# Storing query and key parts once and spreading them on load, in a transformer layer with two routed expert blocks

## The chip, the cores and the metric

One core of a Trainium2 chip runs the whole program in one launch. The metric is device time in microseconds: the median of three runs. TensorE is called PE, VectorE DVE, ScalarE ACT, GpSimd POOL, and SyncE SP; SP issues nearly all transfers.

## What is computed

The layer takes x of 4 x 1024 tokens with 128 features, in float32:

```python
x = x + 0.5 * ffn(layernorm(x))
x = x + attn(layernorm(x))
x = x + 0.5 * ffn(layernorm(x))
```

`ffn` sends each token to one of 8 experts (the largest of 8 gate logits), runs 128 -> 512 -> GELU -> 128 with biases and scales the result by the gate's softmax score. `attn` is causal attention with 16 heads of 8 dimensions. Its two linear layers have LoRA terms:

```python
def lora_linear(x, w, b, la, lb):
    return x @ w.T + b + LORA_SCALE * (x @ la.T @ lb.T)
qkv = lora_linear(x, w_attn, b_attn, la_attn, lb_attn)
...
att = softmax(where(causal, q @ k.T / sqrt(8), -inf))
return lora_linear(att @ v, w_proj, b_proj, la_proj, lb_proj)
```

A row of softmax sums to one, so a constant added to every v comes out of the attention unchanged.

## The kernel before, in words

Each engine has one program, written out in order; semaphores join them. The order on each engine is the order of its program, and a wait holds up all that is behind it.

**Start and first expert block.** SP (from L936) loads x, the weights, a copy of x into the DRAM tensor `rows_d`, then the small inputs of attention: six weight loads, eight `b_qkv` loads (L965, 16 partitions of three values each), `bv_all` (the value bias spread over 128 partitions, L966) and `bp_all` (L967). Behind these, in `store_rows` (L969), it stores the normalised rows and gate scores to `rows_d` (L975) once DVE has written the scores (L1170). POOL's `moe` (L1040) then waits for the token list (L1225) and for that store, and gathers 32 tiles of 128 tokens (L1048). PE, ACT and DVE make 39 visits to experts (`experts`); POOL scatters the results to `x2_d` (L1054).

**Weights of attention.** PE transposes the weights (L725), DVE copies them into `w_all` (`prepare_attention`, L598) with q and k rearranged so that a partition is 16 x dimension + head, and adds the LoRA product.

**Preamble of attention.** SP reads x back (L985), then fills `v_aug` with ones by a 2 MB transfer (L986) and three rows of `k_stk` (L990). DVE takes the statistics of a batch of 1024 tokens (`moments`, L1115); POOL makes the reciprocal root (`deviation`, L1035); DVE normalises four tiles of the batch (`normalise`, L1135) and ACT the other four (`normalise_odd`, L921). Tokens then go in 8 chunks of 512 (`NQK`), two a batch (`NCH`). For a chunk PE transposes (L917), ACT copies the result (L932), PE computes values (L747) into one PSUM bank and q and k (L754) into two others, DVE adds the value bias and moves the values out (`take_value`, L616), ACT writes q and k with their bias as bf16 high parts (L562), DVE subtracts these (`qk_rest`, L623, the instruction at L628), ACT casts the rest (L565), and POOL makes the third part (L496). So q and k are each three bf16 parts. PE writes the next values only when the last are out, and the next q and k only after the rest.

**Stacks.** A dot product of such parts needs seven pairs: `Q_PARTS = (0, 0, 0, 1, 1, 1, 2)` against `K_PARTS = (0, 1, 2, 0, 1, 2, 0)`. `store` (L438) writes q once (L441) and k seven times, in three issues of 3, 3 and 1 copies (L444). `load_stack` (L446) fills, for four heads (a *quad*), two halves of 56 partitions: k in one issue of 56 rows (L452) and q in seven of 8 rows (L454). There are 16 quads and four stack buffers. The first stack is loaded after chunk 1's store has landed (L470), the second after the issue of chunk 3's. In the loop over quads, `quad` (L481) issues the load of the stack two quads ahead and then `pass_maxima` (L457), which sends the negated row maxima through DRAM (L462, L466) into three further rows of the stack.

**Quads.** For each quad PE first computes all scores of pairs of heads to find row maxima (`pair_scores`, L768; L781 and L787), which DVE reduces (L661) from a ring of three PSUM banks; the first 18 of them are done between chunks 4 to 7, and later ones run up to two quads ahead of the real scores (L811), exponentials (ACT, L581) and weighted sums (L830). The first pair of a quad waits for its whole stack (L774).

**End.** Projection, residual, statistics, and the second expert block.

Of the kernel before, what the change touches and what calls it, by code (L numbers as in the profile page):

```python
# [11 lines left out]

# [5 lines left out]
P = 128  # L18
# [13 lines left out]
HEADS = 16  # L32
# [6 lines left out]
K_PARTS = (0, 1, 2, 0, 1, 2, 0)  # L39
STACK_RUNS = 3  # L40
# [7 lines left out]
def macaron_kernel(nc, x, w_attn, b_attn, la_attn, lb_attn, w_proj, b_proj, la_proj, lb_proj,  # L48
# [117 lines left out]
    with ExitStack() as ctx:  # L166
# [21 lines left out]
        bv_all = sb("bv_all", [P, C], F32)  # L188
# [74 lines left out]
        v_aug, at = carve(at, 4 * QT * P)  # L263
# [6 lines left out]
        v_aug = v_aug.rearrange("p (s j h d) -> p s j h d", s=4, j=QT, h=4)  # L270
# [39 lines left out]
        q_d = dram("q_d", [HD, HEADS, 3, N], BF16)  # L310
        k_d = dram("k_d", [len(K_PARTS), HD, HEADS, N], BF16)
# [38 lines left out]
        x_out, ones_out = sem("x_out"), sem("ones_out")  # L350
# [7 lines left out]
        SMALL_LOADS = 16  # L358
# [16 lines left out]
        OUT_RUN = (DMA, STACK_RUNS * DMA)  # L375
        LOADS = 2 * (len(Q_PARTS) + 1)
# [49 lines left out]
        def stored(eng, n):  # L426

            for b in range(min(n, PARTS_RING)):
                for w in range(2):
                    eng.wait_ge(qk_out[b][w], (n - b + PARTS_RING - 1) // PARTS_RING * OUT_RUN[w])  # L430


        def attention_sp(sp):

            q_rows = q_d.rearrange("d h s n -> (d h) s n")
            k_rows = k_d.rearrange("k d h n -> (d h) k n")
# [34 lines left out]
            sp.wait_ge(ones_out, 3 * DMA)  # L471
# [17 lines left out]
        def attention_pool(pool):  # L489


            for n in range(NQK):
                for w in range(2):
# [4 lines left out]
            pool.wait_ge(ones_out, 3 * DMA)  # L498
# [47 lines left out]
        def attention_act(act):  # L546
# [4 lines left out]
            for n in range(NQK):  # L551
                if n % NCH == 0:
                    for _ in range(NCH):
                        next(tr)
                    if n // NCH + 1 < B:
                        normalise_odd(act, 1, n // NCH + 1)
                now = parts[:, n % PARTS_RING, :, :, :]
                for w in range(2):
                    act.wait_ge(qk_put, n * 2 + (w + 1))
                    if n >= PARTS_RING:  # L560
                        act.wait_ge(qk_out[n % PARTS_RING][w], n // PARTS_RING * OUT_RUN[w])
# [36 lines left out]
        def prepare_attention(v, put, own):  # L598

            v.wait_ge(wt_put, 1)  # L600
            def by_head(w):
                return w_all[:, w * C:(w + 1) * C].rearrange("p (d h) -> p h d", d=HD), ps[:, 6, w * C:(w + 1) * C].rearrange("p (h d) -> p h d", d=HD)
# [7 lines left out]
            for w in range(2):  # L610
                mine, new = by_head(w)
# [3 lines left out]

        def take_value(v, g):  # L616

            v.wait_ge(v_mul, g + 1)
            v.tensor_tensor(v_all[:, G4 * g:G4 * (g + 1), :], ps[:, PV_BANK, :].rearrange("p (a c) -> p a c", a=G4),
                            bv_all[:].unsqueeze(1).broadcast_to([P, G4, C]), ALU.add).then_inc(v_got, 1)  # L620

        def attention_dve(v, moments, normalise):
# [114 lines left out]
        def attention_pe(pe):  # L737
            pe.wait_ge(wt_got, 2)
            pe.sem_inc(quad_free, 4)
# [108 lines left out]
            for n in range(NQK):  # L848
# [5 lines left out]
                project(n)  # L854
                if n >= NQK // 2:
# [81 lines left out]
        def _(sp):  # L937
# [521 lines left out]
```

## Time and profile before

| | |
|---|---|
| median of three runs | 782.36 us (780.77 to 783.10) |
| the profiled execution | 781.27 us; span of its instructions 779.5 us |
| PE busy | 646.9 us (83%), mean granted clock 0.920 |
| DVE busy | 562.9 us (72%) |
| ACT busy | 463.8 us (60%) |
| POOL busy | 311.7 us (40%) |
| chain that ended last, by engine | PE 58%, DVE 21%, SP's queue 5%, DMA 5%, issue 4%, ACT 3%, POOL 2% |
| DMA | 59.94 MB in 61617 packets, 77 GB/s over the span |

The profile is of one execution. Busy time is the sum of an engine's instructions; the chain follows, from the last instruction back, whatever released each step, so it says on which engine time was spent in order. "issue" is time in which an engine waited for nothing that the profile shows. The granted clock is PE's, as a share of full speed. DMA's busy share is the mean over 16 DMA engines; as packets overlap, it can be above 1.

### The profile page before, as it was taken

The page shows a single profiled execution, that of the slowest core. Times are in us where ns is not written, and L with a number is a line of the kernel's source. Part 1 is how long each engine was busy: PE and PEld are TensorE (multiplying, and loading weights), DVE is VectorE, ACT ScalarE, POOL GpSimd, SP SyncE. Part 2 cuts the span into 40 slices and gives each one's busy share as a digit, 9 for nine tenths or more (in the row PEclk, how much of TensorE's full clock was granted, in tenths as well). Part 3 has the DMA queues.
Part 4 walks back from the last instruction along what each step waited for, and adds up shares of the span by engine and source line. Part 5 has one row for each costly group of instructions (what it writes and reads, how often), then busy time and mean ns, then how long its engine had stood idle before and what let it go on. Part 6 is the DMA issues. An engine that isn't in the chain of part 4 may idle for free.

```text
span 779.5 us, 21105 instructions
## 1 busy us (share of the span) xinstructions
PE 646.9 (83%) x7426; PEld 376.5 (48%) x7426; DVE 562.9 (72%) x1334; ACT 463.8 (60%) x862; POOL 311.7 (40%) x528
## 2 busy tenths in 40 slices
PE   2549999376649999998999999999999886369996
PEld 1239999242313443343334433443334345159996
DVE  5664443776778999998999999999999109654442
ACT  2505555271317778776877787777777774315554
POOL 5037776342212342234222432244223313047775
PEclk9759999696858999999999999999999999759999
DMA  9663311858330111011101110111010003423211
GB/s 288 164 154 105 100 52 46 222 187 287 121 93 1 53 51 36 19 51 52 37 18 51 52 49 6 51 52 50 21 34 4 5 2 109 114 56 105 86 53 40
DMA packets 61617, 59.94 MB, mean 77 GB/s; under 512 B 9241, under 2 KB 49033, under 8 KB 61516
## 3 DMA queue, kind: packets, MB, share of 16 engines
q1 hardware_dynamic: 56396, 45.74, 20.8%
q0 software_dynamic: 5120, 12.85, 5.7%
q8 instruction: 64, 1.05, 0.6%
q14 instruction: 37, 0.30, 0.1%
HBM read 34.74 MB, written 23.73 MB: 75 GB/s over the span
## 4 chain that ended last, share of the span: by engine, by line
PE 58%; DVE 21%; SPq 5%; DMA 5%; issue 4%; ACT 3%; POOL 2%; POOLq 0%; DVEq 0%; ACTq 0%
DVE mxb L661 14%; PE ps L830 14%; PE ps L1409 9%; PE ps L1421 9%; PE ps L787 9%; PE ps L811 6%; PE ps L781 4%; PE ps L840 2%; DVE stats L1119 2%; ACT arena L581 2%; SPq L948 1%; POOL arena L541 1%; PE ps L754 1%; PE ps L1401 1%; DMA rows_d<-z_sb 1%
## 5 line engine op out<-in xcount | busy, mean ns | idle before, releaser
L661 DVE TENSOR_REDUCE mxb<-ps 128x4 f32<-128x512 f32 x576 | 358.0, 683 | 31.1 <-PE ps L787 26.9
L581 ACT ACTIVATE arena<-ps 128x1024 f32<-128x1024 f32 (+3 forms) x384 | 297.0, 814 | 95.4 <-PE ps L811 90.2
L830 PE MATMUL ps<-arena 128*32 128x256 f32 (+3 forms) x3072 | 182.7, 335 | 5.0 <-POOL arena L541 3.8
L1316 ACT ACTIVATE arena<-ps,arena 128x128 f32<-128x128 f32 x312 | 89.2, 369 | 111.6 <-PE ps L1409 110.8
L541 POOL TENSOR_SCALAR_AFFINE_SELECT arena<-arena 128x256 f32<-128x256 f32 x256 | 101.6, 406 | 123.5 <-ACT arena L581 120.7
L787 PE MATMUL ps<-arena 56*128 56x128 bf16 (+2 forms) x1280 | 116.8, 270 | 20.5 <-DVE mxb L661 17.8
L811 PE MATMUL ps<-arena 59*128 59x512 bf16 (+3 forms) x768 | 122.1, 330 | 7.2 <-ACT arena L581 3.7
L830 PEld LDWEIGHTS ps<-arena 128*32 128x32 f32 x3072 | 66.3, 108 | 83.0 <-issue 62.3
L787 PEld LDWEIGHTS ps<-arena 56*128 56x128 bf16 x1280 | 50.1, 96 | 100.0 <-DVE mxb L661 77.8
L1048 POOL DMA_INDIRECT arena<-rows_d,token x64 | 65.1, 1017 | 73.9 <-DMA rows_d<-z_sb 27.6
L1271 DVE SCALAR_TENSOR_TENSOR arena<-ps,arena 128x128 f32 (+1 forms) x78 | 27.4, 351 | 87.5 <-PE ps L1423 86.4
L1409 PE MATMUL ps<-zT,arena 128*128 (+1 forms) x624 | 86.9, 284 | 0.1
L1421 PE MATMUL ps<-w_sb,arena 128*128 (+1 forms) x624 | 84.2, 279 | 0.6 <-ACT arena L1316 0.6
L1409 PEld LDWEIGHTS ps<-zT,arena 128*128 128x128 f32 x624 | 79.6, 200 | 0.4 <-issue 0.2
L1421 PEld LDWEIGHTS ps<-w_sb,arena 128*128 128x128 f32 x624 | 77.4, 195 | 1.0 <-ACT arena L1316 1.0
L515 POOL CAST nm_parts<-nm 32x128 bf16<-32x128 f32 x16 | 4.5, 281 | 156.9 <-DVE nm L641 156.9
L811 PEld LDWEIGHTS ps<-arena 59*128 59x128 bf16 x768 | 36.8, 94 | 54.1 <-issue 24.9
L781 PE MATMUL ps<-mask_row,mask_one 64*128 64x512 bf16 x256 | 40.8, 398 | 13.5 <-DVE mxb L661 9.9
L1257 DVE COPY arena<-w_sb 128x516 f32 (+1 forms) x78 | 33.5, 430 | 8.2 <-ACT arena L1316 5.4
L925 ACT ACTIVATE z_sb<-x_sb,shift,rstd 128x128 f32<-128x128 f32 x48 | 19.8, 485 | 31.7 <-DVE shift L1139 31.7
L1054 POOL DMA_INDIRECT x_d<-arena,token x32 | 31.7, 992 | 12.6 <-issue 6.6
L1054 POOL DMA_INDIRECT out_dram<-arena,token x32 | 31.7, 989 | 12.7 <-issue 6.7
(166 smaller groups left out, 569.2 us busy)
## 6 DMA issues: line engine op xcount, KB each, us to landing
arena<-k_d SPq DMA_DIRECT2D x32, 224.0 KB
arena<-q_d SPq DMA_DIRECT2D x224, 32.0 KB
k_d<-arena SPq DMA_DIRECT2D x16, 384.0 KB, 3.8
rows_d<-z_sb SPq DMA_DIRECT2D x8, 544.0 KB, 6.1
q_d<-arena SPq DMA_DIRECT2D x8, 384.0 KB, 3.5
x_sb<-in_L_attn_x_dram SPq DMA_DIRECT2D x4, 512.0 KB, 5.7
w_sb<-in_L_ffn_w_dram SPq DMA_DIRECT2D x1, 2048.0 KB, 9.5
rows_d<-in_L_attn_x_dram SPq DMA_DIRECT2D x1, 2048.0 KB, 21.5
```

Source lines behind the costliest of these rows:

```text
L541: pool.affine_select(out=tri, in_=tri, compare_op=ALU.is_ge, fill=0.0, base=0, pattern=[[0, 2], [1, P]], channel_multiplier=-1).then_inc(c ...
L581: act.activation(prob[:, t % PRING, g, :, 0:n], ps[:, 2 * g:2 * g + 2, 0:n], ACT.Exp, scale=SCALE).then_inc(exp_done[g], 1)
L661: v.tensor_reduce(outs, ins, AX_X, ALU.max).then_inc(ring_free, 1)
L781: pe.matmul(ps[:, banks[hh], :].rearrange("p (a k) -> p a k", k=P), mask_one[rows, part, :], mask_row[rows, part:part + 1, :].broadcast_to ...
L787: mm = pe.matmul(ps[:, banks[hh], at:at + n * P], q_stk[rows, q % QUADS, pr, i * P:(i + 1) * P], k_stk[rows, q % QUADS, pr, j * P:(j + n) ...
L811: mm = pe.matmul(ps[:, 2 * g + hh, 0:n], k_stk[rows, r, g, j * P:(j + 1) * P], q_stk[rows, r, g, (c + 1) * CW - n:(c + 1) * CW], start=Tru ...
L830: mm = pe.matmul(ps[32 * h:32 * h + 32, PV_BANK, CW - n + lo:CW - n + hi], v_aug[:, r, j, h, :], prob[:, t % PRING, h // 2, h % 2, lo:hi], ...
L1048: pool.indirect_dma_start(out=xin[:, s, :], out_offset=None, in_=rows_d, in_offset=bass.IndirectOffsetOnAxis(ap=token[:, s:s + 1].bitcast( ...
L1054: pool.indirect_dma_start(out=rows, out_offset=bass.IndirectOffsetOnAxis(ap=token[:, s:s + 1].bitcast(U32), axis=0), in_=xin[:, s, CZ:ROW] ...
L1316: gelu = act.activation(hT[:, n % 2, k, :], ps[:, 2 + n % 2, k * P:(k + 1) * P], ACT.Gelu, bias=w1_now[:, n % 2, F + k:F + k + 1])
L1409: mm = pe.matmul(ps[:, 2 + n % 2, k * P:(k + 1) * P], w1_now[:, n % 2, k * P:(k + 1) * P], zT[:, bass.ds((n - expert[n]) * P, P)], start=T ...
L1421: pe.matmul(ps[:, 6 + u % 2, 0:C], hT[:, u % 2, k, :], w2_sb[:, bass.ds(e, 1), k, :].rearrange("p e c -> p (e c)"), start=(k == 0), stop=F ...
```

## The change

q and k parts are each stored once, per batch, as `[part, dimension, head, token]`; a load repeats a part by a source with a leading repeat of 2, 3 or 1. Per half of a stack that is two k issues (48 rows, 8 rows) and three q issues (24, 24, 8). For this, heads are stored even ones first, so a pair of heads lies together in DRAM (rows of 4 KB); `b_qkv` and the weights are rearranged to match, with twice as many loads and copies. The value bias is multiplied by the projection weights (one matmul) and added to `bp_all`; ACT now copies the values. `v_aug` is set to ones by POOL instead of a transfer. DVE takes the statistics of batches 0 and 1, and those of 2 and 3 only after chunk 1; the normalising of batches 2 and 3 moves to chunks 3 and 4.

```diff
-        q_d = dram("q_d", [HD, HEADS, 3, N], BF16)
-        k_d = dram("k_d", [len(K_PARTS), HD, HEADS, N], BF16)
+        q_d = dram("q_d", [B, 3, HD, HEADS, T], BF16)
+        k_d = dram("k_d", [B, 3, HD, HEADS, T], BF16)
...
             def store(n):
-                cols, now = slice(n * CW, (n + 1) * CW), parts[:, n % PARTS_RING, :, :, :]
-                sp.wait_ge(parts_done, n * 2 + 1)
-                sp.dma_start(q_rows[:, :, cols], now[:, 0]).then_inc(qk_out[n % PARTS_RING][0], DMA)
-                sp.wait_ge(parts_done, n * 2 + 2)
-                for k0, blocks in ((0, 3), (3, 3), (6, 1)):
-                    sp.dma_start(k_rows[:, k0:k0 + blocks, cols], now[:, 1, 0:blocks]).then_inc(qk_out[n % PARTS_RING][1], DMA)
+                b, cols = n // NCH, slice(n % NCH * CW, (n % NCH + 1) * CW)
+                for w, to in enumerate((q_d, k_d)):
+                    sp.wait_ge(parts_done, n * 2 + (w + 1))
+                    sp.dma_start(to[b].rearrange("s d h t -> (d h) s t")[:, :, cols], parts[:, n % PARTS_RING, w]).then_inc(qk_out[n % PARTS_RING][w], DMA)
...
                 for half in range(2):
-                    heads = slice(4 * r + half, 4 * r + half + 3, 2)
-                    src = k_d[:, :, heads, bass.ds(b * T, T)].rearrange("k d h t -> (k d) h t")
-                    sp.dma_start(k_stk[64 * half:64 * half + SR, r, :, :], src).then_inc(stack_in[r], DMA)
-                    for k, part in enumerate(Q_PARTS):
-                        sp.dma_start(q_stk[64 * half + HD * k:64 * half + HD * (k + 1), r, :, :],
-                                     q_d[:, heads, part, bass.ds(b * T, T)]).then_inc(stack_in[r], DMA)
+                    h0 = HEADS // 2 * half + 2 * r
+
+                    def spread(stk, k, src, times):
+                        rows = src.shape[0]
+                        to = stk[64 * half + HD * k:64 * half + HD * k + rows * times, r, :, :].rearrange("p h t -> p (h t)")
+                        sp.dma_start(to, src.unsqueeze(0).broadcast_to([times, *src.shape])).then_inc(stack_in[r], DMA)
+
+                    def parts_of(from_d, lo, hi):
+                        return from_d[b, lo:hi, :, h0:h0 + 2, :].rearrange("s d h t -> (s d) (h t)")
+                    spread(k_stk, 0, parts_of(k_d, 0, 3), 2)
+                    spread(k_stk, 6, parts_of(k_d, 0, 1), 1)
+                    for part in range(3):
+                        spread(q_stk, Q_PARTS.index(part), parts_of(q_d, part, part + 1), Q_PARTS.count(part))
...
             for n in range(NQK):
+                if n in (0, NCH):
+                    deviation(1, n)
+                    deviation(1, n + 1)
...
             pool.wait_ge(v_got, NG)
-            pool.wait_ge(ones_out, 3 * DMA)
+            pool.wait_ge(wt_got, 3)
+            pool.wait_ge(ones_out, 2 * DMA)
...
-                    if n // NCH + 1 < B:
-                        normalise_odd(act, 1, n // NCH + 1)
+                if n in (0, NCH + 1, 2 * NCH):
+                    normalise_odd(act, 1, (n + NCH) // NCH)
                 now = parts[:, n % PARTS_RING, :, :, :]
+                act.wait_ge(v_mul, n + 1)
+                act.copy(v_all[:, G4 * n:G4 * (n + 1), :], ps[:, PV_BANK, :].rearrange("p (a c) -> p a c", a=G4)).then_inc(v_got, 1)
...
-            for w in range(2):
-                mine, new = by_head(w)
+            for w, x in itertools.product(range(2), range(2)):
+                mine, new = by_head(w, x)
                 v.tensor_copy(mine, new)
+            put(v.tensor_copy(bv_cols[:], bv_in[:].broadcast_to([P, P])))
...
-            for g in range(B):
+            def batch_moments(g):
                 v.wait_ge(x_in[g], 2 * DMA)
                 moments(1, g)
-                if 0 < g < 3:
-                    normalise(1, g - 1)
+
+            batch_moments(0)
+            batch_moments(1)
+            normalise(1, 0)
+            normalise(1, 1)
+            v.wait_ge(wt_put, 3)
+            v.tensor_tensor(bp_all[:], ps[:, 7, 0:C], bp_all[:], ALU.add).then_inc(wt_got, 1)
             v.memset(mxb[:], LOWEST).then_inc(mx_clear, 1)
...
-                if n in (NCH, 2 * NCH):
-                    normalise(1, n // NCH + 1)
-                take_value(v, n)
+                if n == NCH:
+                    batch_moments(2)
+                    batch_moments(3)
+                if n in (NCH + 1, 2 * NCH):
+                    normalise(1, (n + NCH) // NCH)
                 qk_rest(n)
...
             pe.wait_ge(wt_got, 2)
+            pe.matmul(ps[:, 7, 0:C], bv_cols[:], w_all[:, 3 * C:], start=True, stop=True).then_inc(wt_put, 1)
...
+                if n == NQK // 2:
+                    pe.wait_ge(wt_got, 3)
...
                 for d in range(HD):
-                    sp.dma_start(b_qkv[HEADS * d:HEADS * (d + 1), :], b_attn.rearrange("(j h d) -> d h j", h=HEADS, d=HD)[d]).then_inc(small_in, DMA)
-            sp.dma_start(bv_all[:], b_attn[2 * C:].rearrange("(o c) -> o c", o=1).broadcast_to([P, C])).then_inc(small_in, DMA)
+                    for half in range(2):
+                        at = HEADS * d + HEADS // 2 * half
+                        sp.dma_start(b_qkv[at:at + HEADS // 2, :], b_attn.rearrange("(j g x d) -> d x g j", x=2, g=HEADS // 2, d=HD)[d, half]).then_inc(small_in, DMA)
+            sp.dma_start(bv_in[:], b_attn[2 * C:].rearrange("(c o) -> c o", o=1)).then_inc(small_in, DMA)
...
-            sp.dma_start(v_aug.rearrange("p s j h d -> p (s j) (h d)"),
-                         ones_f[:].unsqueeze(1).broadcast_to([P, 4 * QT, P])).then_inc(ones_out, DMA)
...
-            for g in range(4):
-                deviation(1, g)
-            attention_pool(pool)
+            for r in range(RING):
+                pool.wait_ge(y_out[r], landed(0, NT - RING + r))
+            pool.memset(v_ones, 1.0).then_inc(v_clear, 1)
+            pool.wait_ge(v_clear, 1)
+            attention_pool(pool, deviation)
```

## Rows read from the trace of the kernel before

**Rows 1.** Chain of waits, 0 to 60 us: start us, us, what.

```profile
34.67 0.43 SPq L965
...
37.94 0.42 SPq L965
...
39.42 0.38 SPq L975
...
42.00 7.67 DMA rows_d<-z_sb
```

**Rows 2.** Timeline of DVE: start us, us, instruction (gmax: softmax sums).

```profile
33.22 0.42 DVE L1170 SCALAR_TENSOR_TENSOR z_sb<-onehot,gmax 128x256 f32<-128x256 bf16 x1
...
48.93 0.19 DVE L1225 TENSOR_TENSOR token<-ps,token_f 128x32 int32<-128x32 f32 x1
```

**Rows 3.** Timeline, 142 to 177 us; in brackets idle time and what ended it.

```profile
154.53 0.69 ACT L562 ACTIVATE arena<-ps,b_qkv 128x512 bf16<-128x512 f32 x1 [0.17 <-PE ps L754]
...
155.92 1.40 DVE L628 SCALAR_TENSOR_TENSOR arena<-ps,b_qkv,arena 128x512 f32<-128x512 f32 x2
...
160.37 2.27 POOL L496 TENSOR_TENSOR arena<-arena 128x512 bf16<-128x512 f32 x2 [0.70 <-ACT arena L565]
...
162.97 2.69 SPq L444 DMA_DIRECT2D k_d<-arena  x3
...
168.43 0.34 SPq L452 DMA_DIRECT2D arena<-k_d  x1
...
168.82 2.35 SPq L454 DMA_DIRECT2D arena<-q_d  x7
...
176.55 0.90 PE L781 MATMUL ps<-mask_row,mask_one 64*128 64x512 bf16 x4 [2.08 <-DMA arena<-q_d]
```

**Rows 4.** One quad, by windows: length, busy us of PE, PEld, DVE, ACT, POOL, PEclk, DMA, GB/s.

```profile
295.11:320.47 25.36, 24.47 (x347) 10.08 (x345) 23.83 (x42) 19.40 (x27) 8.08 (x21) 1.00 0.16 41
```

**Rows 5.** Timeline, a stack's load and the first pair of its quad.

```profile
332.32 0.43 SPq L452 DMA_DIRECT2D arena<-k_d  x1
...
349.04 0.61 PE L781 MATMUL ps<-mask_row,mask_one 64*128 64x512 bf16 x4
```

**Rows 6.** Line views of L441 (q store), then of L462 (store of maxima).

```profile
DMA to landing us min/median/max: 2.9/3.5/3.9
...
DMA to landing us min/median/max: 1.4/1.4/3.4
```

**Rows 7.** Windows, columns as in rows 4: three-row ones, q pieces, q and k stores.

```profile
155.50:156.50 1.00, 0.36 (x3) 0.39 (x4) 1.00 (x2) 0.00 (x0) 0.95 (x1) 1.00 0.22 19
...
229.00:230.00 1.00, 0.55 (x2) 0.04 (x2) 0.90 (x2) 0.00 (x0) 0.00 (x0) 0.50 0.48 127
...
206.00:208.00 2.00, 2.00 (x12) 1.45 (x13) 2.00 (x4) 0.00 (x0) 0.00 (x0) 1.00 1.00 344
```

**Rows 8.** SP's queue at 16-20, 206-208, 255-264 us: packets, MB, time as share.

```profile
q1 hardware_dynamic: 743, 1.51, 103.2%
...
q1 hardware_dynamic: 704, 0.69, 100.1%
...
q1 hardware_dynamic: 606, 0.94, 38.8%
```

**Rows 9.** Timeline, chunk 5 and the projection of chunk 7.

```profile
183.84 3.44 PE L754 MATMUL ps<-zT,w_all 128*128 128x512 f32 x4
...
186.51 0.75 DVE L628 SCALAR_TENSOR_TENSOR arena<-ps,b_qkv,arena 128x512 f32<-128x512 f32 x1 [1.74 <-ACT arena L562]
...
207.29 1.88 PE L754 MATMUL ps<-zT,w_all 128*128 128x512 f32 x4
```

**Rows 10.** Groups of POOL by form: line, tile, shape, count | busy us, mean ns.

```profile
L1011 POOL MEMSET b_rows<- 128x512 f32 x1 | 0.5, 548 | 0.0
```

**Rows 11.** Timeline, DVE's first statistics and POOL's first deviation.

```profile
142.51 1.65 DVE L1119 BATCH_NORM_STATS2 stats<-x_sb 128x6 f32<-128x128 f32 x8 [2.70 <-DMA x_sb<-x_d]
...
145.17 1.67 POOL L1038 TENSOR_TENSOR rstd<-lnw,minus_half 128x8 f32<-128x8 f32 x1 [8.24 <-DVE lnw L1132]
```

More of the change, by code:

```diff
@@ L13 @@
+import itertools
 from contextlib import ExitStack
@@ L38 @@
 Q_PARTS = (0, 0, 0, 1, 1, 1, 2)
-K_PARTS = (0, 1, 2, 0, 1, 2, 0)
-STACK_RUNS = 3
 PARTS_RING = 3
@@ L187, in macaron_kernel @@
         b_qkv = sb("b_qkv", [P, 3], F32)
-        bv_all = sb("bv_all", [P, C], F32)
+        bv_in = sb("bv_in", [P, 1], F32)
+        bv_cols = sb("bv_cols", [P, P], F32)
         bp_all = sb("bp_all", [P, C], F32)
@@ L262, in macaron_kernel @@
         k_stk, at = carve(at, 4 * 2 * T // 2)
-        v_aug, at = carve(at, 4 * QT * P)
+        v_ones, at = carve(at, 4 * QT * P)
         prob, _ = carve(at, PRING * 4 * CW)
@@ L355, in macaron_kernel @@
         y_out = [sem(f"y_out{r}") for r in range(RING)]
-        SMALL_LOADS = 16
+        SMALL_LOADS = 24
         wt_put, wt_got = sem("wt_put"), sem("wt_got")
@@ L374, in macaron_kernel @@
         passed_pool = sem("passed_pool")
-        OUT_RUN = (DMA, STACK_RUNS * DMA)
-        LOADS = 2 * (len(Q_PARTS) + 1)
+        LOADS = 2 * (3 + 2)
         NQK = N // CW
@@ L429, in stored @@
                 for w in range(2):
-                    eng.wait_ge(qk_out[b][w], (n - b + PARTS_RING - 1) // PARTS_RING * OUT_RUN[w])
+                    eng.wait_ge(qk_out[b][w], (n - b + PARTS_RING - 1) // PARTS_RING * DMA)
         def attention_sp(sp):
-            q_rows = q_d.rearrange("d h s n -> (d h) s n")
-            k_rows = k_d.rearrange("k d h n -> (d h) k n")
             def store(n):
-                cols, now = slice(n * CW, (n + 1) * CW), parts[:, n % PARTS_RING, :, :, :]
-                sp.wait_ge(parts_done, n * 2 + 1)
-                sp.dma_start(q_rows[:, :, cols], now[:, 0]).then_inc(qk_out[n % PARTS_RING][0], DMA)
-                sp.wait_ge(parts_done, n * 2 + 2)
-                for k0, blocks in ((0, 3), (3, 3), (6, 1)):
-                    sp.dma_start(k_rows[:, k0:k0 + blocks, cols], now[:, 1, 0:blocks]).then_inc(qk_out[n % PARTS_RING][1], DMA)
+                b, cols = n // NCH, slice(n % NCH * CW, (n % NCH + 1) * CW)
+                for w, to in enumerate((q_d, k_d)):
+                    sp.wait_ge(parts_done, n * 2 + (w + 1))
+                    sp.dma_start(to[b].rearrange("s d h t -> (d h) s t")[:, :, cols], parts[:, n % PARTS_RING, w]).then_inc(qk_out[n % PARTS_RING][w], DMA)
             def load_stack(b, r, u):
@@ L470, in attention_sp @@
             stored(sp, NCH)
-            sp.wait_ge(ones_out, 3 * DMA)
+            sp.wait_ge(ones_out, 2 * DMA)
             load_stack(0, 0, 0)
@@ L486, in attention_sp, with attention_pool @@
             quads(sp, quad)
-        def attention_pool(pool):
+        def attention_pool(pool, deviation):
             for n in range(NQK):
+                if n in (0, NCH):
+                    deviation(1, n)
+                    deviation(1, n + 1)
                 for w in range(2):
@@ L560, in attention_act @@
                     if n >= PARTS_RING:
-                        act.wait_ge(qk_out[n % PARTS_RING][w], n // PARTS_RING * OUT_RUN[w])
+                        act.wait_ge(qk_out[n % PARTS_RING][w], n // PARTS_RING * DMA)
                     act.activation(now[:, w, 0, :], ps[:, 2 + w, :], ACT.Identity, bias=b_qkv[:, w:w + 1]).then_inc(hi_got, 1)
@@ L600, in prepare_attention, with by_head @@
             v.wait_ge(wt_put, 1)
[L601 to L604 removed]
+            def by_head(w, x):
+                return (w_all[:, w * C:(w + 1) * C].rearrange("p (d x g) -> p x g d", d=HD, x=2)[:, x],
+                        ps[:, 6, w * C:(w + 1) * C].rearrange("p (g x d) -> p x g d", d=HD, x=2)[:, x])
+            for w, x in itertools.product(range(2), range(2)):
+                mine, new = by_head(w, x)
                 v.tensor_copy(mine, new)
+            put(v.tensor_copy(bv_cols[:], bv_in[:].broadcast_to([P, P])))
             put(v.tensor_copy(w_all[:, 2 * C:], ps[:, 6, 2 * C:]))
@@ L609, in prepare_attention @@
             own()
-            for w in range(2):
-                mine, new = by_head(w)
+            for w, x in itertools.product(range(2), range(2)):
+                mine, new = by_head(w, x)
                 v.scalar_tensor_tensor(out=mine, in0=new, scalar=LORA_SCALE, in1=mine, op0=ALU.mult, op1=ALU.add)
@@ L614, in prepare_attention @@
                                    op0=ALU.mult, op1=ALU.add).then_inc(wt_got, 1)
[L616 to L620, printed above, removed]
         def attention_dve(v, moments, normalise):
```

4 lines of the change are left out of this document (2 added, 2 removed).

## The prediction

> **What bounds the kernel now.** I read the page's forty slices first, then the chain of waits, then the timeline around its joints. The chain goes through five stretches; the change touches three. *Start to 55 us*: the chain runs along SP's own queue. SP issues eight small loads of `b_qkv` one after the other, 0.466 us apart, then two more, and reaches the store of the normalised rows at 39.42; that store lands at 49.67 and only then does the first gather go out [rows 1]. Nothing SP issues there was late: the scores that the store waits for were written at 33.6, and the token list that the gather also needs came at 49.12, 0.55 us before the store [rows 2]. So every microsecond that SP spends on small loads between 34 and 39 is a microsecond of the run, and what comes next (39 expert visits paced by TensorE) moves as a block. *Preamble of attention, 138 to 232 us*: eight chunks pass through PE, ACT, DVE and POOL, and after two of them SP stores and reloads q and k as stacks. The reader is to see that PE stood 2.08 us, from 174.47, until the last piece of the first stack had landed, and took its first pair at 176.55 [rows 3]; the reload took from 168.43 to 176.50 [rows 3]. *Quads, 232 to 617 us*: sixteen equal turns of 25.36 us with PE busy 24.47 of them [rows 4]. Here the load of a stack is hidden: SP begins it at 332.32 and PE starts that quad's first pair at 349.04, so 16.7 us are free for it [rows 5]. The last two stretches are not touched.
>
> **The change, part by part.** *Bias loads.* Eight more `b_qkv` issues, 8 x 0.466 = 3.7 us on SP, stand ahead of the store of rows; the new `bv_in` load takes the place of `bv_all`. Cover: none but the 0.55 us by which the token list leads, and that is on the other side. The store itself is a transfer that waits for nothing else. From below, an issue as short as those of q pieces (0.34 us a piece, 2.35 for seven [rows 3]) would make it 2.7; from above, 3.7. I take **+3.7**, the same line's own row.
>
> *First chunks earlier.* Before, DVE took statistics of all four batches and the first value ahead of chunk 0's rest, which began at 155.92 although ACT's second high part was there at 155.22 and the first 0.86 us sooner [rows 3]. Moved behind chunk 1, the statistics let the rest begin at about 154.4, 1.5 us sooner. ACT now copies each value (some 0.6 us, the 512-element copy) ahead of the high parts, so chunk 1 keeps about 0.9 us: POOL's last subtraction ends at 161.7 where it ended at 162.64. The key store of chunk 1 is one issue instead of three (162.97 to 165.66 [rows 3]); one 384 KB store lands in 2.9 to 3.9 us, median 3.5 [rows 6], so the reload starts at about 165.5, where it started at 168.43: **-2.9**.
>
> *The reload.* The bytes stay: 896 KB a stack, in rows of 4 KB. Ten issues replace sixteen, but a part that goes to two or three places in the stack is now one transfer whose source has a leading repeat: its outermost count is 2 (keys, 48 rows) or 3 (queries, 24 rows), else 8. What rows show of outermost counts: while only pieces of 8 rows are under way, DMA's busy share is 0.48, that is 7.7 of 16 engines; while the ones for three rows drain it is 0.22, 3.5 engines; stores of 128 rows hold 1.00 [rows 7]. In all of these both sides have the same count, so by the rows alone the destination's 48 could just as well give sixteen engines. The Trainium skill ("DMA: Bandwidth & Descriptors", section "Why a DMA increments its semaphore by 16 and not by 1") says that a transfer runs on the largest number of engines up to 16 that divides the slowest count of both sides, and its "Rules for kernel authors" say that a leading zero-stride broadcast of c copies confines a DMA to at most c engines; the trace agrees as far as equal counts go, and no run yet shows unequal ones. By the destination count the sum would be +3.7 (first rival), by the rule +8.6. I take the source's count: engines that share out one transfer must agree on who moves what, and the coarser side is all that both can be cut by. Then two engines carry, per half, 24 rows of keys, 1 of the extra key part, 8 and 8 of the two repeated query parts and 1 of the last: 42 rows, 84 for the stack, 344 KB. With a queue always full, sixteen engines moved 743 packets of 2 KB in 4 us, 86 ns a packet on each, and 704 of 1 KB in 2 us, 45 ns [rows 8]. So 84 rows are 168 x 86 ns = 14.5 us; with 4 KB packets, one more step of 41 ns a KB, 84 x 167 ns = 14.0. Add 1.4 us, the landing of a small store [rows 6]: **15.9 us** instead of 8.1. In a nearly idle queue 606 packets took 38.8% of sixteen engines' 9 us, 92 ns each [rows 8], or some 112 ns without the small ones: 18.8 + 1.4 = 20.2 us. That is the upper bound; 8.1 is the lower. I take 15.9, since these two queues are never empty. The first stack is then complete at 165.5 + 15.9 = 181.4, PE's first pair 4.9 us later than 176.55: **+4.9**. Behind it everything up to the quads moves along.
>
> *What hides behind that.* Statistics of batches 2 and 3 (5.1 us on DVE) now run from about 159.5 to 164.7, just ahead of chunk 2's rest; POOL's two deviations (1.7 us each) stand ahead of chunk 2's subtraction and delay it by some 0.3 us. ACT's half of the normalisation (1.65 us) moves between chunks 2 and 3, so chunk 4's projection ends near 176.0 instead of 174.47: covered by the stack, and a loss only if the stack came early. Taking the value off DVE (0.69 us, eight times) gives nothing later: in chunk 5 DVE stands 1.74 us for ACT's high part, which stands for PE's projection [rows 9]. The stores behind the reload queue on the same two engines, but ACT needs them three chunks later.
>
> *Priced at nothing.* POOL's memset of 4,096 words: 8 x 0.548 = 4.4 us [rows 10], between about 138.3, when the last row is out, and 145.17, when its first deviation starts [rows 11]; behind it on POOL is that deviation alone. Two more DVE copies and two more scalings of weight halves and the spread of the bias, together about 1 us, lie in DVE's 2.70 us wait for x [rows 11]. One matmul on an idle PE, one 128-wide addition on DVE before chunk 0. PE's new wait for it at chunk 4 and POOL's before the values come over 20 us after it is done.
>
> *Quads.* Fourteen stacks are loaded inside quads. 15.9 us stand against 16.7 free [rows 5]: hidden, with 0.8 us to spare, **0**. Each microsecond beyond costs 14.
>
> **Sum:** 3.7 + 4.9 = 8.6. The profiled execution took 781.27 us (span 779.5, 1.77 around it), so it would take 789.9; it lies 1.1 under the median of 782.36, so I give **791.0**.
>
> **Rivals.** *The stacks spread over all engines after all* (the source count doesn't matter): the reload takes at most its 8.1 us, ends by 173.6, and chunk 4's projection at 176.0 sets the first pair, about where it was. +3.7: 786.1. For it: no row with unequal counts. *The stack doesn't fit a quad*: at 20.2 us PE waits 3.5 us at each of 14 first pairs: 49 + 8.6 + 4.3 for the slower first stack, 844; at 1 us over, about 806. For it: only 0.8 us of slack; against it: full queues ran at 86 ns. *Faster, by the clock*: if the stacks spread and chunk 4 keeps its lead of 1 us or more, PE doesn't stand before the first pair. After such waits PE's granted clock stood at 0.50, the 1.2 GHz level (1.00 at 206 us, 0.50 at 229 us [rows 7]), and projecting chunk 5 took 3.44 us where chunk 7 took 1.88 [rows 9]. Two such projections (3.1 us), about as much again for the values and transposes beside them, and 2 us of earlier start give -8.2 + 3.7, 777.9. It decides from the point at which chunk 4 is projected by about 173.5; against it, ACT's extra work ahead of chunk 3. *No change*: stacks spread, issues at 0.34 us, chunks 1.5 us ahead: +2.7 - 1.5, 783.6.
>
> **How the numbers follow.** Forecast 0.52; spread 0.13; a stack too long for a quad 0.20, half of it within 1 us; faster 0.07; no change 0.08. Runs differ by some 0.3%, 2.3 us, which is what a measurement here can tell from no change. The range runs from 783.0 (no change, spread and forecast inside) to 806.0 (1 us over in each quad); left out are the faster case and the longer half of the late stacks, 0.17. Faster 0.07, same 0.08, slower 0.85.
>
> **What the profile after would show.** The store of rows 3.7 us later and the first visit with it; DMA's share near 0.15 instead of 0.5 while a stack loads; PE waiting some 5 us on the stack before its first pair; quads of 25.36 us still, their first pairs starting close after the stack. Quads longer than that with PE waiting on the stack mean the second rival; a share of 0.5 or more means the first, and the term of 4.9 is wrong. A store of rows that isn't later would break the first term.

## The result and the profile after

The changed kernel takes **791.7 us** (median of 4 runs, 789.1 to 792.8) where the kernel before took 781.6 beside it: ratio 1.0116, 95% interval 1.0077 to 1.0154, or 6 to 12 us more. The forecast was 791.0. The profiled execution after has a span of 790.7 us, 11.2 more than that of before. Line numbers here are of the kernel after: the stack loads are L449 (keys and queries), the bias loads L980, the store of rows L990, the first pair L792.

The chain of waits (start us, us, what), first along SP and then through the preamble; it answers to [rows 1, 3]:

```profile
39.85 0.30 SPq L980
...
41.13 0.38 SPq L990
...
44.18 7.31 DMA rows_d<-z_sb
...
139.57 4.20 DMA x_sb<-x_d
...
143.80 1.66 DVE stats L1134 x8
...
155.37 0.75 DVE arena L631
...
160.14 2.28 POOL arena L500 x2
...
162.44 2.62 DMA k_d<-arena
...
171.08 10.23 DMA arena<-q_d
181.45 1.03 PE ps L792 x4
```

The small bias loads now take 0.30 each and the store starts at 41.13, 1.71 later. The inputs of the attention are there at 143.80, 1.29 later. Chunk 0's rest starts at 155.37 and the key store of chunk 1 lands after 2.62 us, so the load starts 3.2 us earlier than in [rows 3]. But its last piece, issued at 171.08, lands only at 181.31. The timeline of SP and PE shows both ends:

```profile
165.26 1.16 SPq L449 DMA_DIRECT2D arena<-k_d  x2
166.47 1.93 SPq L449 DMA_DIRECT2D arena<-q_d  x3
168.44 1.13 SPq L449 DMA_DIRECT2D arena<-k_d  x2
169.62 1.89 SPq L449 DMA_DIRECT2D arena<-q_d  x3
...
173.93 3.51 PE L765 MATMUL ps<-zT,w_all 128*128 128x512 f32 x4
181.45 1.03 PE L792 MATMUL ps<-mask_row,mask_one 64*128 64x512 bf16 x4 [4.01 <-DMA arena<-q_d]
```

The first stack takes 165.26 to 181.31: **16.05 us** where it took 8.1. PE has projected chunk 4 at 177.44 and stands 4.01 us for the stack. The windows while only the stack loads (length, busy us and counts of PE, PEld, DVE, ACT, POOL, PEclk, DMA share, GB/s):

```profile
167.00:169.00 2.00, 1.36 (x4) 0.38 (x2) 2.00 (x5) 1.98 (x5) 2.00 (x3) 1.00 0.20 59
169.00:171.00 2.00, 1.09 (x8) 0.85 (x8) 1.51 (x3) 1.81 (x4) 0.70 (x1) 1.00 0.30 100
```

Shares of 0.20 and 0.30 are 3.2 and 4.8 of 16 engines; q pieces alone had 7.7 [rows 7]. Inside the quads the next stack shows it longer, since little else is under way:

```profile
262.00:266.00 4.00, 4.00 (x70) 1.75 (x64) 3.63 (x7) 2.64 (x5) 1.97 (x6) 1.00 0.11 25
266.00:270.00 4.00, 4.00 (x62) 1.82 (x58) 3.54 (x8) 3.29 (x6) 2.37 (x4) 1.00 0.23 78
270.00:274.00 4.00, 3.73 (x59) 1.87 (x56) 3.96 (x9) 1.84 (x5) 1.98 (x5) 1.00 0.20 74
274.00:278.00 4.00, 3.57 (x58) 1.55 (x62) 3.61 (x7) 4.00 (x5) 0.00 (x0) 1.00 0.13 53
```

**Where the 11.2 us of the two profiles lie.** Inputs 1.29 later; from inputs to the first pair 37.65 instead of 34.04 (+3.61); from there to the first store of maxima 48.39 instead of 46.71 (+1.68); fifteen turns of the quads 390.27 instead of 386.40 (+3.87); the end +0.75. The experiments below say which of these belong to the change. Two can't be put down to the repeat. One is the +1.68: chunk 7's projection took 3.46 us at a granted clock of 0.55, near the lower of the two levels (1.2 GHz is 0.50); in before it took 1.88 at 1.00. A second profile of the same kernel (run 9 below) has the lower level again, but so has run 6, in which nothing of the change stands. Chunk 7's projection in the kernel after, in run 9 and in run 6:

```profile
211.58 3.46 PE L765 MATMUL ps<-zT,w_all 128*128 128x512 f32 x4
...
210.46 3.43 PE L765 MATMUL ps<-zT,w_all 128*128 128x512 f32 x4
...
205.82 3.56 PE L754 MATMUL ps<-zT,w_all 128*128 128x512 f32 x4
```

Over the fourteen profiles here its granted clock was 0.51 to 0.56 in nine, 1.00 in three (before, runs 3 and 8) and 0.74 or 0.75 in two. Whether the change makes the lower level likelier is not shown. The other is most of the +3.87: in some turns the store of the maxima takes over 3 us to land instead of 1.4, and the turn is longer. The chain in the quads:

```profile
361.84 3.26 DMA nm_d<-nm_parts
...
393.41 0.63 SPq L449
...
399.20 11.29 DMA arena<-q_d
...
517.81 3.11 DMA nm_d<-nm_parts
```

The turn that starts with the store at 361.84 took 28.61 us, that at 517.81 26.93, most others 25.34; the one turn where the chain runs through a stack took 25.77. That stack's load goes from 393.41 to 410.49, 17.1 us, which is a little over the 16.7 that were free in before [rows 5]. Before had one long landing, 3.35 us [rows 6], and one turn of 27.33.

### The profile page after: what moved, and what is told of

Read it like the earlier page. It is cut to its first block, busy times and chain, and to the rows that moved or that the text cites. A ratio compares the mean times of both kernels' runs of the same rounds, so it can differ in the third digit from the quotient of the medians.

```text
span 790.7 us, 21017 instructions
## 1 busy us (share of the span) xinstructions
PE 653.1 (83%) x7428; PEld 378.4 (48%) x7428; DVE 558.6 (71%) x1332; ACT 468.3 (59%) x870; POOL 315.0 (40%) x529
## 3 DMA queue, kind: packets, MB, share of 16 engines
q1 hardware_dynamic: 42876, 39.37, 16.6%
## 4 chain that ended last, share of the span: by engine, by line
PE 57%; DVE 17%; DMA 9%; SPq 7%; issue 4%; ACT 3%; POOL 3%; POOLq 0%; DVEq 0%; ACTq 0%
PE ps L841 13%; DVE mxb L664 11%; PE ps L1424 9%; PE ps L1436 9%; PE ps L798 8%; PE ps L822 6%; PE ps L792 4%; DMA arena<-q_d 3%; PE ps L851 2%; ACT arena L588 2%; DMA nm_d<-nm_parts 1%; SPq L449 1%; SPq L961 1%; DVE stats L1134 1%; DMA arena<-nm_d 1%
## 5 line engine op out<-in xcount | busy, mean ns | idle before, releaser
L792 PE MATMUL ps<-mask_row,mask_one 64*128 64x512 bf16 x256 | 41.4, 402 | 16.0 <-DVE mxb L664 10.2
```

The costliest lines, as they stand in the source:

```text
L792: pe.matmul(ps[:, banks[hh], :].rearrange("p (a k) -> p a k", k=P), mask_one[rows, part, :], mask_row[rows, part:part + 1, :].broadcast_to ...
```

## The experiments

Theory A, the prediction's: a leading repeat leaves a transfer to 2 or 3 engines, and the two fullest carry 84 rows. The traces don't name the engines of a transfer; their number is inferred from DMA's share and from the times. The rivals: B, the load is slow for another reason (rows of 4 KB, the new layout); C, the loss lies in the moved statistics, ACT's copies or the small loads. For each run the table gives the ratio to before with its interval; the start of the first statistics, where the inputs have landed; the first load, start to landing (where the pair did not wait for it: not shown); and from the inputs to the first pair and to the first store of maxima.

| run | ratio to before | inputs at | load us | first pair | maxima |
|---|---|---|---|---|---|
| before | 1 | 142.51 | 8.1 | 34.04 | 80.75 |
| after | 1.0116 (1.0077 to 1.0154) | 143.80 | 16.05 | 37.65 | 86.04 |
| 1 all copies | 1.0036 (1.0005 to 1.0068) | 143.69 | - | 33.39 | 82.10 |
| 2 q copies | 1.0073 (1.0039 to 1.0107) | 145.08 | 13.87 | 35.73 | 83.29 |
| 3 k copies | 1.0022 (0.9990 to 1.0054) | 144.18 | - | 33.66 | 80.28 |
| 4 store first | 1.0102 (1.0063 to 1.0141) | 140.86 | 16.17 | 39.26 | 85.76 |
| 5 k copies, store first | 0.9984 (0.9956 to 1.0012) | 142.36 | - | 33.64 | 80.24 |
| 6 before, store first | 0.9958 (0.9926 to 0.9990) | 141.53 | - | 33.90 | 82.67 |
| 7 before, 16 pieces | 1.0035 (1.0002 to 1.0069) | 142.95 | 8.64 | 34.57 | 81.33 |
| 8 as 5, statistics back | 0.9989 (0.9959 to 1.0020) | 141.25 | 10.9 | 34.32 | 79.25 |
| 9 after again | 1.0118 (1.0073 to 1.0162) | 142.63 | 16.16 | 37.75 | 86.07 |
| 10 as 3 again | 1.0030 (1.0004 to 1.0056) | 143.41 | - | 33.58 | 82.41 |
| 11 before, narrow | 1.0141 (1.0098 to 1.0184) | 141.56 | 16.64 | 42.52 | 89.61 |
| 12 after, statistics back | 1.0092 (1.0056 to 1.0129) | 145.61 | 16.26 | 39.85 | 86.86 |

**1 to 3: the repeats as issues of their own.**

```diff
-  sp.dma_start(to, src.unsqueeze(0).broadcast_to([times, *src.shape])).then_inc(stack_in[r], DMA)
+  for i in range(times):
+      sp.dma_start(to[i * rows:(i + 1) * rows], src).then_inc(stack_in[r], DMA)
...
-  LOADS = 2 * (3 + 2)
+  LOADS = 2 * (7 + 3)
```

(Run 2 does so for the 8-row parts of the query alone, LOADS 18; run 3 for the 24 rows of the key alone, LOADS 12.)

> The changed kernel with every repeat as an issue of its own: per stack 2 x (3 + 7) = 20 issues instead of 10, with no broadcast in any source; layout, stores and everything else stay. Theory A (a leading repeat of 2 or 3 leaves the transfer to 2 or 3 engines, and the two that carry most take 84 rows of 4 KB): no engine carries more than 24 rows any more, so SP's issues set the load, as before the change: 8 to 9 us instead of 16.05 for the first stack. The first pair then waits for the projection of chunk 4 (177.4) instead of the stack (181.3): -4.0 us. The stacks fit their window of 16.7 us, every quad takes 25.3 to 25.4 us, and the waits of the pairs for the stacks (10.8 us in all) go: -3.5 us. In all about 784.2 us, range 782.5 to 786. Rival B (the load is slow for another reason: the 4 KB rows, the new layout, the same rows read three times at once): still about 16 us for the first stack and 791.7 +- 1 in all. Rival C (the loss lies in the moved statistics, the copies of the values on ACT or the small loads): the load falls to 8 to 9 us, but the time stays within 2 us of 791.7.

> The changed kernel with the repeats of the query parts alone as issues of their own (7 instead of 3 per half), those of the key parts left as a leading repeat of 2. Theory A counts per half 24 rows of the key (48 rows on 2 engines), 1 and 7 rows on the fullest engine: 32, so 64 per stack x 2 x 86 ns = 11.0, and 1.4 to the landing: first stack 12.4 us (16.05 in the changed kernel). First pair at 177.7, quads almost clean: 784.3 us, range 783 to 787. Rival B: about 16 us and 791.7.

> The changed kernel with the repeat of the key parts alone as issues of their own (2 + 1 instead of 1 + 1 per half), those of the query parts left as leading repeats of 3. Theory A counts per half 2 x 2 rows of the key (24 rows on 12 engines), 1, and 2 x 8 + 1 rows of the query on the fullest engine: 22, so 44 per stack x 172 ns = 7.6, and 1.4 to the landing: first stack 9.0 us. First pair at 177.4, set by the projection of chunk 4; quads at 25.35: 784.1 us, range 782.5 to 786. Rival B: about 16 us and 791.7. A in which only the number of rows read counts would make this equal to the run with the query's copies; A as counted makes this load 3.4 us shorter than that one.

What ended PE's idle time before the first pair's line, from the view of that line, in the kernel after, in run 2 and in run 1 (us, times):

```profile
...
  DMA arena<-q_d: 10.8, 13
  issue: 9.4, 7
```

```profile
...
  issue: 13.8, 19
  DMA arena<-q_d: 2.0, 1
```

```profile
  DVE mxb L665: 33.2, 65
  issue: 11.3, 18
```

In run 1 the stack has gone from the list and the pair follows the projection at once (33.39). The windows of the same stretches in run 1 have DMA's share at 0.36 and 0.49 where after had 0.20 and 0.30, and in the quad the stack is in by 270:

```profile
167.00:169.00 2.00, 1.07 (x3) 0.19 (x1) 2.00 (x4) 2.00 (x6) 2.00 (x3) 1.00 0.36 100
169.00:171.00 2.00, 1.09 (x8) 0.86 (x8) 1.51 (x3) 1.75 (x4) 0.41 (x1) 1.00 0.49 152
```

```profile
262.00:266.00 4.00, 4.00 (x62) 1.83 (x58) 3.54 (x8) 3.22 (x6) 2.36 (x5) 1.00 0.42 129
266.00:270.00 4.00, 3.73 (x58) 1.87 (x55) 3.97 (x9) 1.84 (x5) 1.98 (x5) 1.00 0.14 33
270.00:274.00 4.00, 3.57 (x58) 1.55 (x62) 3.61 (x7) 4.00 (x5) 0.00 (x0) 1.00 0.00 0
```

Rows of 4 KB, layout and bytes are the same in both, so rival B falls, and most of the time comes back (1.0116 to 1.0036 and 1.0022), so C falls as the main cause. Between the parts A's order holds, the key's repeat being the heavier (24 of 42 rows): without the query's the load takes 13.87 us. Its chain of waits, the last piece to the pair:

```profile
174.00 6.67 DMA arena<-q_d
180.81 0.61 PE ps L796 x4
```

That is 1.5 more than the 12.4 expected; 174 ns a row, what after's 84 rows give, makes 12.5, and what the rest is stays open. The run's median, 787.1 us, also lies just above the range that was expected (783 to 787). Run 3's load was over before the pair, so its 9.0 was not seen; run 8, with the same loads and an earlier chunk 4, shows 10.9 with a wait of 0.50 us, 1.9 more than was counted. So the count of rows gives the order of the three loads, but falls short by 1.5 to 1.9 us where a repeat is mixed with transfers that spread.

The repeat also costs time at the issue. In run 3 the key's two issues of 24 rows have no repeat and the query's first two of 24 rows have one of 3:

```profile
166.10 0.73 SPq L451 DMA_DIRECT2D arena<-k_d  x2
...
167.22 1.96 SPq L453 DMA_DIRECT2D arena<-q_d  x3
```

The first take some 0.35 us each; in the kernel after, an issue with a repeat takes 0.63 to 0.71. Ten issues keep SP from 165.26 to 171.51 there, 6.25 us, where sixteen in before took 168.43 to 173.92, 5.5 us. The issues do not make the load long, though: after the last of them has started, at 171.08, 10.2 us pass until it lands.

**4 and 6: the small loads behind the store.** In both the block from `wattn_in` to `bp_all` moves from ahead of `store_rows(0)` to behind it; nothing else.

```diff
-            sp.dma_start(wattn_in[:], ...)
-            ...
-            sp.dma_start(bp_all[:], ...)
...
             store_rows(0)
+            sp.dma_start(wattn_in[:], ...)
+            ...
+            sp.dma_start(bp_all[:], ...)
```

> The changed kernel with the 24 small loads of the attention moved on SP behind the store of the normalised rows. Theory: the 8 added issues cost what they delay that store; without any of the 24 ahead of it the store starts at about 33.7 instead of 41.1 us and lands before the token list (49.1), which then sets the gather: first gather about 2.4 us earlier than 51.5, and 789.3 us in all, range 788 to 791. Rival: what is won at the gather is lost again before the attention (a later wait takes it up, or the loads now delay something behind the store), and the time stays at 791.7 +- 0.8.

> The kernel before with its 16 small loads behind the store and nothing else. Theory: the gather goes from 49.77 to the token list (49.2), and the inputs land some 1.6 us earlier (140.9 instead of 142.51, as in the changed kernel with the store first); the rest is as before: 780.3 us, range 779 to 782. It says how much of the previous run's gain has nothing to do with the change.

The timeline of run 4: the store starts at 33.68, and the gather now waits for the token list, no longer for the store.

```profile
33.68 3.98 SPq L977 DMA_DIRECT2D rows_d<-z_sb  x4
48.73 0.19 DVE L1238 TENSOR_SCALAR token_f<-ps 128x32 f32<-128x32 f32 x1 [0.33 <-PE ps L1398]
48.95 0.19 DVE L1240 TENSOR_TENSOR token<-ps,token_f 128x32 int32<-128x32 f32 x1
50.05 1.50 POOL L1061 DMA_INDIRECT arena<-rows_d,token  x1 [27.03 <-DVE token L1240]
```

The inputs of run 4 land 2.94 us earlier than after's, but its time falls by 1.1 us only, with intervals wider than that: 1.6 us are lost again before the first pair (39.26 against 37.65): chunk 0's projection took 3.17 us at a granted clock of 0.59, where after's took 1.88 at 1.00, it became part of the chain, and the load started 22.95 us behind the inputs instead of 21.46. Run 6 is the one version that beats both kernels, 0.9958; it has nothing of the change.

**7: the 16 pieces in the kernel before.**

```diff
-  sp.dma_start(b_qkv[HEADS * d:HEADS * (d + 1), :], ...[d]).then_inc(small_in, DMA)
+  for half in range(2):
+      h = slice(HEADS // 2 * half, HEADS // 2 * (half + 1))
+      sp.dma_start(b_qkv[HEADS * d + h.start:HEADS * d + h.stop, :], ...[d, h]).then_inc(small_in, DMA)
```

> The kernel before with the biases of query and key loaded in 16 issues of 24 elements instead of 8 of 48, and nothing else. The prediction priced the 8 added issues at 0.466 each, +3.7 us on the start of the store and on everything behind. Read from the changed kernel, 16 small ones take 0.344 each instead of 0.466: the store starts 1.7 us later, the inputs land 1.3 us later: 783.2 us, range 782.3 to 784.5. If the prediction's price were right: 785.3.

The store starts at 40.81, 1.39 later than in [rows 1], the inputs 0.44 later; the ratio says 2.7 us, 0.2 to 5.4, so it allows either price. Between executions the inputs move by more than what is asked for: with 16 pieces ahead of the store (after and runs 1, 2, 3, 7, 9, 10, 12) they land at 143.9 in the mean (142.6 to 145.6), with 8 (before, run 11) at 142.0. The issue times don't scatter so. Counted from the load of `b_rows` with which this stretch of SP's work begins, the store starts 7.95 us later with 8 pieces and 9.63 to 9.66 us later with 16, in every profile that has the pieces ahead of the store: 1.7 us more. That load in before and in the kernel after:

```profile
31.47 0.26 SPq L956 DMA_DIRECT2D b_rows<-bias_d  x1
...
31.49 0.25 SPq L969 DMA_DIRECT2D b_rows<-bias_d  x1
```

**5, 8 and 12: both mends, and the statistics put back.** Run 5 is run 3 and run 4 in one. Runs 8 and 12 put the statistics of batches 2 and 3 back in run 5 and in the kernel after; ScalarE's odd halves and GpSimd's deviations follow.

```diff
-            batch_moments(0)
-            batch_moments(1)
-            normalise(1, 0)
-            normalise(1, 1)
+            for g in range(B):
+                batch_moments(g)
+                if 0 < g < 3:
+                    normalise(1, g - 1)
```

> The changed kernel with the repeat of the key parts as issues of their own and the 24 small loads behind the store, both at once, to see whether the change then beats the kernel before. Theory (narrow load and small loads are the whole loss): the two effects add, since they lie in different stretches. By the profiles: inputs at 140.9 (142.51 before), 80.3 us from there to the first maxima stored as in the run with the key's copies (80.75 before) and 384.5 for the quads (386.4 before): about 2 to 4 us below before, 779.5 us, range 777.5 to 781.5. Rival (moved statistics or copies on ACT cost something of their own): the same as before or slower, 782 to 784.

> The run with the key's copies and the store first, with the statistics of batches 2 and 3 put back ahead of chunk 0 (VectorE, ScalarE and GpSimd order as in the kernel before). Theory: the first load starts about 3 us later (from 163 to 166) and takes 9 to 10 us, which ends at about 175 to 176, still no later than the projection of chunk 4; so the moved statistics bring and cost nothing: within 1 us of the run it is compared with. Rival (the moved statistics hold up chunk 4 and with it the first pair): 1 to 3 us faster than that run. Second rival (the earlier load is worth what the change wanted): 2 to 3 us slower than that run.

> The changed kernel, narrow load kept, with the statistics of batches 2 and 3 put back ahead of chunk 0. Beside the wide load, putting them back changed nothing (0.9989 against 0.9984). Here the load sets the first pair: it starts about 3 us later, so the stack lands about 3 us later (184.3 instead of 181.3 with the inputs at 143.8) and everything behind it too: 794 us, 2 to 4 us above the changed kernel. Rival (the earlier start is worth nothing here either): the same as the changed kernel within 1 us.

Run 5 is 1.3% below after and can't be told from before; the 2 to 4 us below before that were expected did not come clear of the noise (1.2 us, interval -0.9 to 3.4). With a load that spreads, the moved statistics change nothing that can be measured (0.9989 against 0.9984): chunk 4's projection sets the first pair either way. With the narrow load they bring the load forward by 2.0 us (23.46 to 21.46 us behind the inputs) and the first pair by 2.2 (39.85 to 37.65 and 37.75), where 3 had been expected of both; and run 12 is not slower than run 9 (1.0092 against 1.0118). Its first store of maxima is 0.8 us behind after's, so part is given back by then. The expected 2 to 4 us in the time did not come, a miss; 2 us would still fit the two intervals.

**9 and 10: after and run 3 once more on one chip.** No edit to either.

> The changed kernel as it is, a second time and on the same chip as the next three. Ratio 1.0116 again, about 791 us. What is asked: by the profiles the narrow load costs 3.65 us at the first pair (181.45 against 177.8) and some 1.2 us of late stacks in the quads, 4.9 us together; by the medians of the first comparison (791.7 against 783.4) it costs 8. If the profiles have all of it, this run lies 4 to 6.5 us above the next one; if long trips of the maxima through DRAM (3.1 to 3.7 us instead of 1.4, two quads of 26.9 and 28.6 us in the changed kernel's profile) come with the narrow load, it lies 7 to 9 us above it and its profile has two or more quads over 26.5 us again.

> The changed kernel with the repeat of the key parts as issues of their own, a second time beside the changed kernel itself. First pair at the end of chunk 4's projection, 35.5 us or so after the inputs land less 1.8 (177.84 - 144.18 = 33.7); ratio to before 1.0022 as in the first comparison, about 783.5 us; 4 to 6.5 us below the changed kernel if the profiles show the whole price of the narrow load, 7 to 9 if not.

The difference is 0.0088, 6.9 us, between the two expectations. The second explanation (long landings of the maxima come with the narrow load) has the profiles against it: run 9 had no long landing and run 10 had two. This pair alone would not decide it, since run 9's profile is of the fastest of its six executions (785.5 us, median 791.1) and run 10's of the slowest of its twelve (789.2, median 784.2); but over all fourteen profiles there were eleven, only three of them in the five with both repeats. Run 9's fifteen turns took 385.40 us, less than before's 386.40 with its one long landing, although pairs still waited for stacks now and then:

```profile
PEld ps L792 <- DMA arena<-q_d: 5.0, 9, 0.6
PEld ps L822 <- DMA arena<-nm_d: 4.8, 15, 1.2
PE ps L792 <- DMA arena<-q_d: 4.1, 1, 4.1
```

The 4.1 is the first pair; nine waits of at most 0.6 us hardly lengthened the turns (25.33 to 25.45 between the first and the last, but for one of 26.39).

**11: the suspected cost put into the kernel before.** Its layout, its stores and its order of work stay.

```diff
-  sp.dma_start(k_stk[...], src).then_inc(stack_in[r], DMA)
-  for k, part in enumerate(Q_PARTS):
-      sp.dma_start(q_stk[...], q_d[:, heads, part, ...]).then_inc(stack_in[r], DMA)
...
+  spread(k_stk, 0, k_d[0:3, :, h, cols].rearrange("k d t -> (k d) t"), 2)
+  spread(k_stk, 6, k_d[6, :, h, cols], 1)
+  for part in range(3):
+      spread(q_stk, Q_PARTS.index(part), q_d[:, h, part, cols], Q_PARTS.count(part))
```

> The kernel before, stores and everything else as they are, with its stacks loaded by leading repeats: 48 rows of the key from three blocks read twice, the query parts read three times, one head at a time (20 issues per stack instead of 16, rows of 2 KB). The suspected cost put into the kernel that lacks it. Theory A: two engines carry 168 rows of 2 KB, 168 x 86 ns + 1.4 = 15.9 us from 168.4, so the first stack lands at 184.3, the first pair waits 7.8 us longer than in before (176.55), and the quads lose about 1.2 us: 790.6 us, range 788.5 to 793. Rival B (4 KB rows or the new layout made the load slow, not the repeat): 8 to 10 us for the load, 781.6 to 783.

Its chain of waits and the timeline of its first pair:

```profile
167.39 0.67 SPq L457
...
179.89 4.14 DMA arena<-q_d
184.08 1.04 PE ps L787 x4
```

```profile
172.09 3.44 PE L760 MATMUL ps<-zT,w_all 128*128 128x512 f32 x4
184.08 1.04 PE L787 MATMUL ps<-mask_row,mask_one 64*128 64x512 bf16 x4 [8.55 <-DMA arena<-q_d]
```

The load takes 16.64 us (15.9 expected), PE stands 8.55 for it, and the kernel takes 1.0141 times as long as before: the repeat alone, without layout, statistics or copies, makes the loss. Part of this load is issue time: its 20 issues, most of them with a repeat, keep SP from 167.39 to beyond 179.89, so that run 11 by itself does not tell a slow issue from few engines, and its agreement with 15.9 is in part luck. Here the stacks were also late in the quads: fourteen turns took 364.2 us, before 361.7, of which 2.0 are its one long turn.

## Why the prediction was right, and where not

**The repeat: right.** 15.9 us were forecast, 16.05, 16.16, 16.17 and 16.26 measured, and 16.64 in run 11. This was the step that the rows left open, and the source's count decided it. That is what the Trainium skill ("DMA: Bandwidth & Descriptors", section "Rules for kernel authors") states of a leading broadcast; the times agree (1.0036 and 1.0022 of before without the repeat in runs 1 and 3, 1.0141 with it in run 11), though no trace here names the engines. The price of a row, 172 ns from full queues [rows 8], was right to 1.4% for the first stack ((16.05 - 1.4) / 84 = 174 ns). The first rival (spread over all engines) falls by the same rows. The stores behind the reload did not keep to two engines, as the prediction had it: between 173 and 175 us, with the load still under way, DMA's share was 0.92.

**The term of the first pair: mis-sized.** Counted from the inputs it was to be +4.9 and is +3.6 (4.1 against the mean of runs 1, 3, 5 and 10). The step that failed is the start of the load: chunk 1's last subtraction came 1.5 us earlier, not 0.9, and the key store, alone in the queues, landed in 2.62 us, where the median of 3.5 [rows 6] had been taken; 165.26 is 21.46 behind the inputs, forecast 165.5 in before's time, 23.0.

**The bias loads: mis-sized.** "8 x 0.466 = 3.7": the store came 1.7 later, and the inputs 1.3 in the pair of profiles and 1.9 in the means. The step took the old line's row for pieces of half the size. 24 elements took 0.344 from issue to issue, 48 took 0.466, so it was 16 x 0.344 - 8 x 0.466 = 1.8. The lower bound of 2.7 left the old loads at their number and had only the new ones short.

**The quads: right to about 1 us, without the slack.** Nought was forecast, with 0.8 us to spare. Where the chain runs through a load in the quads of a kernel with the changed layout and both repeats (one in after, one in run 4, four in run 12), it took 16.6 to 17.4 us against 16.7 free, so the 0.8 us were not there; only late loads show in the chain. What they cost is small: of the profiles without a long landing, the fifteen turns took 385.4 and 386.1 us with the narrow load (runs 9 and 4) and 384.5, 385.0 and 385.4 without (runs 3, 1 and 8). The second rival shows in run 11, where eight turns of the chain run through a stack, at 2.5 us in fourteen turns, or 4.5 if before's long turn is left out.

**Hidden work: right.** The memset took 3.51 us from 139.62 and had its place; DVE still waited 1.78 us for x, 2.70 before [rows 11]. Chunk 4's projection ended 33.6 us behind the inputs, forecast 33.5 (176.0 - 142.51), but this was luck: it took 3.51 us at a granted clock of 0.53, where before's took 1.88 at 1.00, and the forecast has no such term. Run 8 against run 5 shows nothing that the moved statistics cost or bring where the load spreads. ACT's copies were not tried by themselves.

**The sum.** 791.0 against 791.7, but not term by term: the profiles show 1.3 to 1.9 for the small loads and 4.1 to 4.8 for the repeat (first pair; first maxima 86.0 against 81.3 in the mean of runs 1, 3, 5 and 10), and up to 1 for late stacks: some 6 or 7 us, in the lower part of the interval of 6 to 12. So that the total came out within 1 us is in part luck. Medians give 6.9 to 7.3 us for the key's repeat, with intervals that reach down to 3. Some 2 to 3 us of the middle value are in no profile here, and single executions differ by as much: the clock of chunk 7 (1.7) and long landings of the maxima (turns 1.6 to 4.7 longer). That stays open.

## What to carry to other kernels

Look at the outermost counts of both sides of a transfer: a repeat placed there saves issues (ten a stack instead of sixteen), but no issue time here (6.25 us against 5.5), and it leaves the transfer to few engines, which the DMA share and the landing tell. When a stage waits for the last of several inputs, bringing one forward pays only until the next is last: here that is chunk 4's projection, which ends 4 us ahead of the stack. And before a sum is believed, look at two or three profiles of the same kernel: of what appeared in one pair of profiles as 5.5 us of the change, the quads' 3.9 are not in the second, and the clock's 1.7 are there again, but in a kernel without the change as well. Look, too, at where the profiled execution stands among the others of its kernel.

## What was not expected of the hardware

A small load of 24 four-byte elements keeps SP 0.30 us and one of 48 0.42, so splitting one costs 0.22 from issue to issue, not another 0.47. The same store of 24 KB of maxima landed in 1.4 us in most turns and in 3.1 to 3.7 in eleven of some 220, in kernels of either kind. Eight of the eleven lie in the sixth or seventh turn, between 354 and 387 us; what delays them the profiles don't show. PE's clock in chunk 7 came out at either level in executions of one and the same kernel: the projection took 1.88 us at a granted clock of 1.00 in run 3 and 3.52 us at 0.51 in run 10, and the stretch from the first pair to the first maxima was 46.6 and 48.8 us long.
